# Feed-forward scale and shift applied by feature behind the turn, in a kernel on eight cores

### Which function is being tuned?

```python
# x (32, 512, 512) f32, t (32, 512), mask (32, 512); D = 512, hidden 2 * D
m = mask[:, :, None]
shift, scale, gate_msa = jnp.split(silu(t) @ ada_w + ada_b, 3, axis=1)
norm = jnp.where(m, _layernorm(x) * (1.0 + scale[:, None]) + shift[:, None], 0.0)
fwd = gelu(norm @ ssm_w1 + ssm_b1) @ ssm_w2 + ssm_b2           # exact gelu
bwd = the same with the bwd weights (the two flips cancel)
x = x + gate_msa[:, None] * jnp.where(m, fwd + bwd, 0.0)

shift_mlp, scale_mlp, gate_mlp = jnp.split(silu(t) @ ffada_w + ffada_b, 3, axis=1)
ff_norm = _layernorm(x) * (1.0 + scale_mlp[:, None]) + shift_mlp[:, None]
h = gelu_tanh(ff_norm @ ff_w1 + ff_b1)
return x + gate_mlp[:, None] * (h @ ff_w2 + ff_b2)
```

### What was edited?

The feed-forward's tokens are only centred and divided by their deviation before the turn. Scale and shift are kept as `[feature, chunk, row]` tables of 32 columns a chunk, made by four small matmuls with a 32-column `pick` matrix in place of the spread; the parts are copied by ScalarE with no rows added, and the bias columns (`ffada_b`'s too) come through one turn with the other bias vectors and are added in `keep`. VectorE multiplies and adds in the PSUM bank behind each turn (`modulate`, `add_shift`), the table broadcast over columns. In tile 0 two chunks are turned before the scale's parts and two behind. In all layer 1 steps the low input pieces' matmuls come behind the eight others. `spread` is filled later.

```diff
+            def centre(pipe, t, tokens):
+                dve.wait_ge(pipe.mean_done, J * t + J)
+                for j in range(J):
+                    dve.wait_ge(pipe.rstd_ready, 2 * t + 1 + (j == J - 1))
+                    nc.vector.tensor_scalar(xhat[:, j, :], tokens[:, j, :], mean_var[:, j, 0:1], rstd[:, j:j + 1],
+                                            ALU.subtract, ALU.mult).then_inc(pipe.xhat_ready, 1)
+            def by_token(bank):
+                return bank[:, :].rearrange("p (j b q) -> p j b q", j=J, b=B)
+            def to_tokens(table):
+                return table.rearrange("p (o b u) -> p o b u", o=1, u=1).to_broadcast([P, J, B, PER])
+            def modulate(pipe, t, k, bank, by):
+                dve.wait_ge(pipe.x_turned, K * t + k + 1)
+                nc.vector.tensor_tensor(by_token(bank), by_token(bank), to_tokens(by), ALU.mult).then_inc(pipe.scaled, 1)
+            def add_shift(pipe, t, k, bank, plus):
+                dve.wait_ge(pipe.scaled, K * t + k + 1)
+                nc.vector.tensor_tensor(by_token(bank), by_token(bank), to_tokens(plus), ALU.add).then_inc(pipe.shifted, 1)
+            def chunk_input(pipe, t, k, between=lambda: None):
+                modulate(pipe, t, k, ps_x[k % 2], scaleT[:, k, :])
+                between()
+                add_shift(pipe, t, k, ps_x[k % 2], shiftT[:, k, :])
...
# VectorE, tile 0
             measure(b, 0, x_tile(0), [x0_in[j // 2] for j in range(J)])
+            centre(b, 0, x_tile(0))
+            dve.wait_ge(columns_turned, 1)
+            nc.vector.tensor_copy(columns[:, :], ps_h[0][:, 0:2 * M + 2 * K]).then_inc(columns_ready, 1)
...
             find_3()
...
-            add_parts(0, ps_x[0], scale_b)
...
-                nc.vector.scalar_tensor_tensor(out=xhat[:, j, :], in0=ps_x[0][:, :], scalar=1.0, in1=xhat[:, j, :],
-                                               op0=ALU.add, op1=ALU.mult).then_inc(b.scaled, 1)
...
-            add_parts(1, ps_x[1], shift_b)
...
-                nc.vector.tensor_tensor(part, part, shift.rearrange("p (o n) -> p o n", o=1).to_broadcast([P, J, P]),
-                                        ALU.add).then_inc(b.xhat_ready, 1)
+            keep(0, scaleT, ps_x[0], scale_col, 0, K)
             for k in range(K):
+                modulate(b, 0, k, ps_o[k], scaleT[:, k, :])
+            for k in range(K):
+                if k == 0:
+                    keep(1, shiftT, ps_h[1], shift_col, 0, 1)
+                if k == 1:
+                    keep(2, shiftT, ps_x[1], shift_col, 1, K)
+                add_shift(b, 0, k, ps_o[k], shiftT[:, k, :])
             low_input(b, 0, range(K), ps_o)
...
# VectorE, tile 1
-            scale(b, 1, x_tile(1), xhat, scale_b)
-            normal(b, 1, xhat, shift_b)
+            centre(b, 1, x_tile(1))
             dve.wait_ge(xa_in, DMA)
             measure(a, 0, xa)
             dve.wait_ge(tables_ready, 4)
+            chunk_input(b, 1, 0)
+            scale(a, 0, xa, xa, scale_a, (0, 1))
             low_input(b, 1, chunks=(0,))
-            scale(a, 0, xa, xa, scale_a, (0, 1))
+            chunk_input(b, 1, 1)
+            scale(a, 0, xa, xa, scale_a, (2, 3))
             low_input(b, 1, chunks=(1,))
-            scale(a, 0, xa, xa, scale_a, (2, 3))
...
-            low_input(b, 1, chunks=(2,))
+            chunk_input(b, 1, 2)
             dve.wait_ge(gate_b2_ready, 1)
             based(0)
+            low_input(b, 1, chunks=(2,))
+            chunk_input(b, 1, 3)
             low_input(b, 1, chunks=(3,))
             normal(a, 0, xa, shift_a)
             gate_tile(0)
...
# VectorE, tiles 2 and 3 (t)
-            scale(b, t, x_tile(t), xhat, scale_b)
-            normal(b, t, xhat, shift_b)
+            centre(b, t, x_tile(t))
...
-            low_input(b, t)
+            for k in range(K):
+                chunk_input(b, t, k)
+                low_input(b, t, chunks=(k,))
...
# TensorE, entrance
             strips(ps_x[0], early[:, 0, :, :], early_in[0:2])
...
+            pe.wait_ge(b.xhat_ready, J)
+            turn_first(0)
+            turn_first(1)
...
+            for k in range(K):
+                last = pick_parts(0, ps_x[0], k)
+            last.then_inc(first_done, 1)
+            turn_first(2)
+            turn_first(3)
+            strips(ps_x[1], early[:, 1, :, :], early_in[2:4])
...
+            pick_parts(1, ps_h[1], 0).then_inc(first_done, 1)
+            for k in range(1, K):
+                last = pick_parts(1, ps_x[1], k)
...
# TensorE, layer1
                     for k in range(K):
+                        if m == 0:
+                            pe.wait_ge(pipe.y_hi_ready, K * s + k + 1)
+                        nc.tensor.matmul(to, w1_hi[:, k, part], y_hi[:, k, :], start=(k == 0), stop=False)
+                        nc.tensor.matmul(to, w1_lo[:, k, part], y_hi[:, k, :], start=False, stop=False)
+                    for k in range(K):
                         if m == 0:
                             pe.wait_ge(pipe.y_lo_ready, K * s + k + 1)
-                        nc.tensor.matmul(to, cut_hi, hi, start=(k == 0), stop=False)
-                        nc.tensor.matmul(to, cut_hi, lo, start=False, stop=False)
-                        last = nc.tensor.matmul(to, cut_lo, hi, start=False, stop=(k == K - 1))
+                        last = nc.tensor.matmul(to, w1_hi[:, k, part], y_lo[:, k, :], start=False, stop=(k == K - 1))
```

More of the change, by code:

```diff
@@ L64, in build @@
         raw = sb("raw", [P, 4, J, D])
-        table_a, table_b = sb("table_a", [P, 4, D]), sb("table_b", [P, 4, D])
+        table_a, table_b = sb("table_a", [P, 4, D]), sb("table_b", [P, 2, D])
         scale_a, shift_a, gate_a, b2_a = [table_a[:, i, :] for i in range(4)]
-        scale_b, shift_b, gate_b, gate_b2 = [table_b[:, i, :] for i in range(4)]
+        gate_b, gate_b2 = [table_b[:, i, :] for i in range(2)]
+        scaleT, shiftT = sb("scaleT", [P, K, B]), sb("shiftT", [P, K, B])
         with nc.sbuf_tensor("finding", [P, 3 * W], F32) as finding, nc.sbuf_tensor("exact", [P, W], F32R) as exact:
@@ L73, in build @@
         early = first[:, 0:2 * K * D].rearrange("p (i k n) -> p i k n", i=2, k=K)
-        biases = first[0:2 * M, 2 * K * D:2 * K * D + P]
+        biases = first[0:2 * M + 2 * K, 2 * K * D:2 * K * D + P]
         slot_no = finding[0:J, 0:SLOTS]
@@ L85, in build @@
         cond_sb, silu_sb = whole[0:B, 0, :], whole[0:B, 1, :]
[L86 removed]
+        siluT, spread, pick = sb("siluT", [P, K, B]), sb("spread", [P, P]), sb("pick", [P, B])
         ident = sb("ident", [P, P])[:, :]
         one = sb("one", [P, 1])
[L89 to L90 removed]
+        columns = sb("columns", [P, 2 * M + 2 * K])
+        b1_b, b1_a = columns[:, 0:M], columns[:, M:2 * M]
+        scale_col, shift_col = columns[:, 2 * M:2 * M + K], columns[:, 2 * M + K:2 * M + 2 * K]
         mask_u8 = sb("mask_u8", [P, C], mask.dtype)
@@ L414, in _ @@
             nc.scalar.activation(silu_sb, cond_sb, ACT.Silu).then_inc(silu_done, 1)
+            row = 0
             with nc.allow_non_contiguous_dma(reason="rows of 512 bytes"):
[L416 to L421, removed]
+                for vec in (ff_b1, ssm_b1, bwd_b1, ffada_b[D:2 * D], ffada_b[0:D]):
+                    n = vec.shape[0] // P
+                    act.dma_start(biases[row:row + n, :], vec.rearrange("(m p) -> m p", p=P)).then_inc(columns_in, DMA)
+                    row += n
             def load_table(func):
@@ L455, in _ @@
             load_table(ACT.Gelu_apprx_tanh)
+            for i in range(2):
+                act.wait_ge(parts_done, i + 1)
+                cut(whole[:, i, :], ps_x[i][:, :]).then_inc(parts_ready, 1)
             act.wait_ge(w1_in[0], DMA)
@@ L458, in _ @@
             cut_w1(1)
-            for k in range(K):
-                act.wait_ge(b.x_turned, k + 1)
-                cut(y_hi[:, k, :], ps_o[k][:, :]).then_inc(b.y_hi_ready, 1)
+            cut_input(b, b.shifted, 0, range(K), ps_o)
             act.wait_ge(w1_in[1], DMA)
@@ L464, in _ @@
             cut_w1(3)
[L465 to L469, removed]
+            act.wait_ge(columns_ready, 2)
             def cut_weights(m):
@@ L654, in _ @@
                 rows = slice(B * k, B * k + B)
[L655 to L658, removed]
+                nc.vector.tensor_copy(pick[rows, :], ident[rows, rows]).then_inc(pick_ready, 1)
             measure(b, 0, x_tile(0), [x0_in[j // 2] for j in range(J)])
+            centre(b, 0, x_tile(0))
@@ L660, in _ @@
+            dve.wait_ge(columns_turned, 1)
+            nc.vector.tensor_copy(columns[:, :], ps_h[0][:, 0:2 * M + 2 * K]).then_inc(columns_ready, 1)
+            dve.wait_ge(columns_ready, 1)
+            nc.vector.tensor_scalar(scale_col, scale_col, 1.0, None, ALU.add).then_inc(columns_ready, 1)
             find_3()
[L661 to L664, removed]
@@ L680, in _, with keep @@
-            dve.wait_ge(parts_done, 2)
-            add_parts(1, ps_x[1], shift_b)
-            dve.wait_ge(b.scaled, J)
-            for k in range(K):
```

(84 more changed lines are left out.)

62 lines of the change are left out of this document (31 added, 31 removed).

### Where does the old version spend its time?

How to read it: one execution, slowest core, us unless ns; L and a number is a source line. 1 busy time by engine, 2 the same in 40 slices (tenths; PEclk the granted TensorE clock), 3 DMA queues, 4 the chain that set the end, 5 groups by cost and what they waited for, 6 DMA issues and landing times.

```text
span 247.5 us, 3064 instructions; the slowest of 8 cores (246.4 to 247.5 us)
## 1 busy us (share of the span) xinstructions
PE 235.8 (95%) x1192; PEld 193.1 (78%) x1192; DVE 134.3 (54%) x243; ACT 86.3 (35%) x148; POOL 65.3 (26%) x64
## 2 busy tenths in 40 slices
PE   4968999999999999999999999999999999999991
PEld 4726788538888888887799999888888888888891
DVE  6778244649979822692538332527994282235231
ACT  3204878440010455601058852345201125440000
POOL 5204789802200220063038782060030000000000
PEclk9999999999999999999999999999999999999999
DMA  6999999299820675000410450220000004001111
GB/s 108 296 321 334 258 330 321 70 279 247 250 112 0 254 183 168 3 0 0 110 61 3 169 172 0 95 59 30 0 0 0 3 0 171 0 4 44 42 45 48
DMA packets 11924, 28.39 MB, mean 115 GB/s; under 512 B 1109, under 2 KB 2405, under 8 KB 10880
## 3 DMA queue, kind: packets, MB, share of 16 engines
q1 hardware_dynamic: 11216, 26.81, 34.7%
q0 software_dynamic: 512, 1.13, 2.1%
q10 hardware_dynamic: 176, 0.21, 0.2%
HBM read 22.82 MB, written 5.83 MB: 116 GB/s over the span
## 4 chain that ended last, share of the span: by engine, by line
PE 90%; DMA 4%; DVE 2%; SPq 1%; ACT 1%; issue 0%; DVEq 0%
PE ps_h L960 12%; PE ps_o L968 12%; PE ps_h L962 12%; PE ps_h L961 12%; PE ps_o L970 11%; PE ps_o L969 11%; DMA early<-in_L_cond_ffada_w 4%; PE ps_x L934 2%; PE ps_h L1031 2%; PE ps_o L1047 2%; PE ps_h L1032 2%; PE ps_h L1033 2%; PE ps_o L1046 2%; PE ps_o L1045 2%; PE ps_x L904 2%; DVE xhat L678 1%
## 5 line engine op out<-in xcount | busy, mean ns | idle before, releaser
L597 DVE TENSOR_TENSOR h_lo<-whole,h_hi 128x512 fp32r<-128x512 f32 (+1 forms) x40 | 29.2, 731 | 58.7 <-ACT h_hi L451 58.5
L968 PE MATMUL ps_o<-w_hi,h_hi 128*128 128x512 f32 (+1 forms) x128 | 50.6, 395 | 0.0
L960 PE MATMUL ps_h<-y_hi,w_hi 128*128 128x512 f32 x128 | 50.1, 392 | 0.0
L962 PE MATMUL ps_h<-y_hi,w_lo 128*128 128x512 f32 x128 | 49.8, 389 | 0.0
L961 PE MATMUL ps_h<-y_lo,w_hi 128*128 128x512 f32 x128 | 49.8, 389 | 0.0
L970 PE MATMUL ps_o<-w_hi,h_lo 128*128 128x512 f32 (+1 forms) x128 | 49.1, 384 | 0.0
L969 PE MATMUL ps_o<-w_lo,h_hi 128*128 128x512 f32 (+1 forms) x128 | 49.0, 383 | 0.0
L450 ACT ACTIVATE whole<-ps_h,b_all 128x512 f32<-128x512 f32 (+1 forms) x40 | 26.1, 653 | 56.6 <-PE ps_h L962 48.6
L962 PEld LDWEIGHTS ps_h<-y_hi,w_lo 128*128 128x128 f32 x128 | 24.0, 188 | 5.0
L960 PEld LDWEIGHTS ps_h<-y_hi,w_hi 128*128 128x128 f32 x128 | 24.0, 188 | 5.0
L961 PEld LDWEIGHTS ps_h<-y_lo,w_hi 128*128 128x128 f32 x128 | 24.0, 188 | 4.9
(11 more groups left out here) (143 smaller groups left out, 310.6 us busy)
## 6 DMA issues: line engine op xcount, KB each, us to landing
raw<-in_L_cond_ff_w SPq DMA_DIRECT2D x3, 1024.0 KB, 14.7
x_sb<-in_x SPq DMA_DIRECT2D x3, 1024.0 KB, 7.1
out<-x_sb SPq DMA_DIRECT2D x3, 1024.0 KB, 4.2
early<-in_L_cond_ffada_w SPq DMA_DIRECT2D x4, 512.0 KB, 11.3
raw<-in_L_cond_ada_w SPq DMA_DIRECT2D x2, 1024.0 KB, 12.5
raw<-in_L_cond_ssm_w SPq DMA_DIRECT2D x2, 1024.0 KB, 16.7
raw<-in_L_cond_bwd_w SPq DMA_DIRECT2D x2, 1024.0 KB, 12.4
x_sb<-in_x SPq DMA_DIRECT2D x2, 512.0 KB, 7.0
```

What stands on the lines that cost most here:

```text
L597: nc.vector.tensor_tensor(h_lo[:, m, 0:width], whole[:, m % 2, 0:width], h_hi[:, m, 0:width].bitcast(F32), ALU.subtract).then_inc(pipe.h_l ...
L960: nc.tensor.matmul(to, cut_hi, hi, start=(k == 0), stop=False)
L962: last = nc.tensor.matmul(to, cut_lo, hi, start=False, stop=(k == K - 1))
L968: nc.tensor.matmul(to, hi, w2_hi[:, m, part], start=(m == 0), stop=False)
```

### What were the times without the change?

| | |
|---|---|
| median of 3 runs | 249.97 us |
| the profiled execution's own time | 249.37 us |
| its span on the slowest core | 247.5 us (246.4 to 247.5 over the cores) |
| PE busy | 235.8 us, 95% |
| DVE busy | 134.3 us, 54% |
| ACT busy | 86.3 us, 35% |
| POOL busy | 65.3 us, 26% |
| chain that ended last: PE / DMA / DVE | 90% / 4% / 2% |

### What was predicted before the run?

TensorE was taken to bound the kernel from 24.07 us almost without a gap to the end. Sum: 249.97 - 1.1 + 0.6 + 0.4 = 249.9 us, with unseen slack 249.7 us; range 248.4 to 251.6 us.

### Did it help?

Change in run time: +0.59%.

The changed kernel takes 251.74 us (median of 22 runs, 250.19 to 254.45); the kernel before, beside it on the same chips, 250.91 us (median of 22 runs, 249.11 to 271.21). The comparison leaves out, as slow executions, nine runs of before near 270 us and the four longest of the changed kernel (253.99 us and over), and the medians of what is left are 249.84 and 251.61 us. The ratio is 1.0059, with a 95% interval of 1.0035 to 1.0083: slower by 0.6%, or 1.5 us. The forecast was 249.7 us with 251.6 as its upper bound.

The account below looks back on a forecast made before the run.

Parts of the forecast that it names:

- The entrance: Before tile 0's layer 1: the tile is turned while the tables are made; first step ends at 25.7 for 26.8, gain 1.1 us.
- some slack: Whole kernel: unseen slack takes the summed time from 249.9 to 249.7 us.
- Tile 1: VectorE's last low piece comes about 79.7 for 76.50 us, hidden low pieces start near 88; TensorE stands about 0.6 us.
- the strongest way to the other side: PSUM broadcast passes far over 0.63 us, or tiles 1 and 2 stall TensorE two or three us each: about 255.2 us.
- Tile 2: Turns 2.0 us apart, a chunk takes about 2.9 us in series; copies ahead of a turn come about 0.4 us late.
- Tile 3: With 3.2 us between turns, it hides the longer series of a chunk.

### Why was the prediction wrong?

The forecast was 249.7 us, a gain of 0.3; measured was a loss of 1.5 us (ratio 1.0059, 1.0035 to 1.0083), with 251.74 us just above the range's end of 251.6.

**The main cause, which the forecast did not have: 1.5 us outside the span.** The step that failed is the frame of the sum: every term was a stretch of TensorE's time, added to 249.97 us, and the part of the time that lies outside the cores' spans was put at no change without a reason. It is 1.75 to 1.94 us in all 49 runs of the kernel before whose spans were kept, and 3.18 to 3.55 us in all 22 of the changed kernel. VectorE's program had grown from 685 to 698 instructions, those of a fallback branch that is never taken included, and one more transfer of 8,192 bytes of instructions lands 2.9 us behind the last instruction. That the length of the program makes it was shown from both sides: 16 instructions put into that never-taken branch of the kernel before raised the part outside from 1.8 to 3.6 us, with the late packet; taking 16 out of the changed kernel's branch brought it from 3.3 back to 1.8 us, without the late packet, and the time from a ratio of 1.0059 to 1.0018 (0.9984 to 1.0052). With that shorter program the time was 250.26 us, inside the forecast's range. The branch stands at the end of VectorE's program, which passes it by a jump. The Trainium skill ("Runtime: NRT & Kernel Launch", section "Instruction fetch mechanics") says that each sequencer fetches its program in blocks through a DMA queue of its own, and: "A taken branch whose target isn't in the current 2-page window forces a DMA fetch of the target page before execution can continue". The traces agree with a late fetch at the end; that the jump is what makes it late is argued from that sentence and was not tried by itself. The same section calls the crossing of a block "mostly hidden"; here, behind the last instruction, 1.5 us came with it, and the measurement decides.

**The entrance, right in kind, too small in size, and not the same on all cores.** Forecast was a gain of 1.1 us ahead of tile 0: the first step of layer 1 starting at 21.4 us and ending at 25.7. On core 0 it started at 20.5 us and the next step at 24.6 us, where the kernel before had 26.6 on that core: a gain of 2.0 us, since the first table was ready 0.9 us sooner than estimated (scaling from 16.1 us, not 17.0; shifts from 19.05, not 20.1). But the forecast took one core for eight. The turn of the bias vectors was placed ahead of the strips (the product of the condition with its weights) and waits for a small transfer; on two cores of the profiled execution it waited 2.3 and 2.7 us, strips then took 1.94 us for 1.06, on the first of them at a granted clock of 0.50, and layer 1 started at 23.8 and 25.4 us. Two more cores lost speed behind shorter waits for the strips' own weights and started at 22.2 and 22.7 us. Over the cores the first step's activation came at 24.87 to 29.74 us, where it was 26.50 to 27.18 before. With ten more idle matmul calls in the wait all eight started at 20.6 to 21.4 us, so the half speed is what cost. (Such a wait can lose as much as was measured: put into the kernel before, with up to 3.9 us of waiting on a core, it took the time to 251.5 us, but then wholly inside the span, the slowest core's being 249.7 us.) What counts is the slowest of eight: the middle core's span fell by 0.3 us (247.1 to 246.8) and the slowest one's rose by 0.3 (248.0 to 248.3). So the entrance gained nothing in the time, and in the median lost little; but the slowest core then ranged from 246.8 to 250.9 us over the runs, and with the wait filled only from 247.2 to 248.1. That the shorter program alone brings the time into the forecast's range is therefore in part luck: a larger gain on some cores was lost to a spread over the cores that the forecast did not have. The forecast's last 0.2 us, "some slack", had no source, and no run shows it.

**Tile 1, right.** A stall of 0.6 us was forecast, since VectorE's last low piece of the tile comes later. The tile's layer 1 went from 19.04 to 19.64 us on core 0, and by 0.6 us on every core. The delays behind it were close as well: VectorE's last low piece was forecast 3.2 us later (79.7 for 76.5) and the hidden layer's low pieces 3.5 us (88 for 84.5). On core 0 they came at 77.5 and 85.5 us for 76.2 and 84.3, with TensorE 1.9 us ahead of its old dates at that point, so 3.1 us later for both against TensorE's work. The passes in PSUM took 0.63 to 0.70 us, as estimated, so the strongest way to the other side, far longer passes, did not happen.

**Tile 2, about half.** Forecast 0.4 us, measured 0.2 us on core 0 from the masked part's last step to tile 2's first. Tile 3 hid its input but for 0.05 us, as said.

**A loss nobody forecast.** From the last step of tile 0's layer 1 to the first of tile 1's, 34.5 to 34.6 us became 34.6 to 35.3 us over the eight cores. One operation of VectorE there takes 1.38 us for 0.69 on core 2 while GpSimd works on a table, and TensorE then waits 0.94 us for VectorE; that the first makes the second is only argued.

On core 0 the stages add up: 2.0 us gained in the entrance; given back 0.1 ahead of tile 1, 0.6 in it, 0.1 in the masked part, 0.2 into tile 2 and 0.2 in tile 3 and the end. That is 0.8 us gained, and the span went from 246.7 to 245.9 us.

**What stays open.** Where the limit lies between 685 and 698 instructions, and whether the whole length or that of the branch alone sets it: the branch has 402 and 390 instructions in the programs without the late packet, 406 and 417 in those with it. Whether another engine's program can set it as well. Why the kernel with the shorter program and the bias turn moved has a slowest core of 248.7 us and the one with only the turn moved 247.75. Whether a kernel with the short program and the wait filled would be faster than the kernel before was not tried; its slowest core's 247.85 us and 1.8 us outside would give about 249.65 us, an estimate, some 0.1 to 0.3 us under it.

### What carries over to other kernels?

Read the measured time less the span of the slowest core before and after, beside the span itself: a part outside that moves the same in every run is no scatter, and a cause for it is looked for behind the last instruction. Instructions that never run need not be free: 16 of them cost 1.8 us here, and leaving 16 out of a longer program gave 1.5 us back. A rarely taken branch is kept short, or its length is varied once, with nothing else. A change in an entrance is judged on all cores, since the gain on a typical core is lost if one in eight falls to half speed: a wait for a small transfer on TensorE is filled with idle matmuls, which kept the eight cores' starts within 0.9 us here; with the wait moved behind the strips they still spread over 1.7 us and more.

### What did the runs show of the hardware?

- A late fetch of instructions, 2 to 3 us behind the last instruction, came with 1.5 to 1.8 us more outside the span, on or off with 16 instructions in a branch that is never taken; its packet has 8,192 bytes. It was there on all eight cores with 698 or 700 instructions in VectorE's program, and on none with 682 or 685.
- A wait of 2.3 us between matmuls was followed by over 1 us at full speed and then by 7 us at granted clock 0.50, in which TensorE was busy almost without a gap (core 1, 14 to 21 us). The same wait with matmuls in it kept it at 1.00. A gap of 1.53 us and one of 0.80 us in the strips were also followed by half speed (core 5 of the kernel with the shorter program and the turn moved); one of 1.38 us in the same place in the kernel before was not (core 0, granted 1.00 throughout).
- The record of the granted clock can miss a fall: on core 4 it says 1.00 from 8 to 24 us while strips take 1.94 us for 1.06. The length of equal matmuls is the surer sign.
- A transfer of a few rows of the bias released TensorE as late as 13.3 us while the weights' large transfers filled the queues (DMA share 0.97 to 1.07 from 8 to 14 us on that core).
- Multiplying in a PSUM bank by a table broadcast over columns took VectorE 0.63 to 0.70 us for 128x512, no longer than the plain subtractions beside it (0.69 us).
